# Transposing through memory, and Gram matrices from row products in two of eight chunk pairs

### What does this kernel compute?

```
# layer 0
v = groupnorm(x, 32 groups)
LL, LH, HL, HH = haar_2d(v)            # sums and differences of 2x2 blocks
each band is mixed over channels:  W_band @ band + b_band
x = x + inverse_haar_2d(bands)
# layer 1
v = groupnorm(x, 32 groups)
s = dct1_2d(v)                         # cosine transform over both axes
low  = einsum("bixy,ioxy->boxy", s[:, :, :32, :32], weights1)
high = einsum("bixy,ioxy->boxy", s[:, :, -32:, :32], weights2)
x = x + dct1_2d(low and high in a zero field)
```

### What was edited?

Seven of the eight batches no longer transpose on TensorE. ScalarE copies the transform along w of each chunk into one of four staging buffers and writes it to a scratch tensor in memory (256 KB per chunk); the sync queue, between its input loads, reads it back with rows on the partitions, 4 MB per batch in runs of 256 B, in two halves. The rounds of those batches are 8 + 2, from chunk 6 on. Pairs 1 and 4 of each batch are "plain": VectorE does only the column butterflies, TensorE forms products of even and odd rows in a bank of its own (three per row and s in place of two), ScalarE copies them, and two matmuls merge them into the Gram matrices; the transform along w sums even and odd rows by two matmuls in place of one.

```diff
+PITCH = HP * C + 1024
+PLAIN = (1, 4)
+    a_scr = nc.dram_tensor("a_scr", (B - 1, P, PITCH), F32, kind="Internal").ap()
...
+        def a_rows(b, s, i):
+            at = C * s + MODES * i
+            return (a[b % 2][:, at:at + MODES, :],
+                    a_scr[b, at:at + MODES, 0:HP * C].rearrange("m (r c) -> r m c", c=C))
...
+            def load_turned(b, s):
+                if s == 0:
+                    for i in range(STAGES):
+                        sp.wait_ge(a_stored[i], 16 * (CHUNKS // STAGES) * (b + 1))
+                    if b >= 2:
+                        sp.wait_ge(x_done, rounds_done(b - 2, TURNS + WAVES - 1))
+                for i in range(2):
+                    sp.dma_start(*a_rows(b, s, i)).then_inc(a_in[b % 2][s], 16)
...
                 load(n)
+                if k in (8, 9) and b > 0:
+                    load_turned(b - 1, k - 8)
...
@@ VectorE: butterfly(d)
+                if is_plain(d):
+                    dve.wait_ge(aw_done, 2 * d - 2)
+                    for s, op in enumerate((ALU.add, ALU.subtract)):
+                        ins = dve.tensor_tensor(plain2[d % 2][:, :, s, :, 0:C],
+                                                x[:, :, 0, :].rearrange("p r (j c) -> p r j c", j=2),
+                                                x[:, :, 1, :].rearrange("p r (j c) -> p r j c", j=2), op)
+                    ins.then_inc(hat_ready, 1)
+                    return
...
@@ TensorE
+            def gram_plain(n, z):
...
+                for r in range(CHUNK):
+                    for s in range(2):
+                        even, odd = slice(C * s, C * s + C), slice(C - C * s, 2 * C - C * s)
+                        at = s * (C + 1)
+                        first = opening and r == 0 and s == 0
+                        pe.matmul(ps_both[even, at:at + C + 1], z[:, r, s, 0, 0:C], z[:, r, s, 0, :],
+                                  start=first, stop=False, skip_group_check=True)
+                        ins = pe.matmul(ps_both[odd, at:at + C + 1], z[:, r, s, 1, 0:C], z[:, r, s, 0, :],
+                                        start=first, stop=r == CHUNK - 1, skip_group_check=True)
+                    for s in range(2):
+                        even, at = slice(C * s, C * s + C), s * (C + 1)
+                        ins = pe.matmul(ps_both[even, at:at + C], z[:, r, s, 1, 0:C], z[:, r, s, 1, 0:C],
+                                        start=False, stop=r == CHUNK - 1, skip_group_check=True)
...
@@ along_w(n)
+                if is_plain(n // 2):
+                    for j in range(2):
+                        for s in range(2):
+                            for i in range(2):
+                                q = 2 * s + i
+                                ins = pe.matmul(ps_aw[n % 2][MODES * q:MODES * q + MODES, :],
+                                                tab("minus_dw" if i * j else "dw")[:, s * MODES:(s + 1) * MODES],
+                                                z[:, :, s, j, 0:C], start=j == 0, stop=j == 1, skip_group_check=True)
+                    ins.then_inc(aw_done, 1)
+                    return
...
@@ along_h(b, w)
-                if w == 0:
+                if b < B - 1 and w % 4 == 0:
+                    pe.wait_ge(a_in[b % 2][w // 4], 32 * (b // 2 + 1))
+                elif w == 0:
                     taken(b, TURNS)
...
@@ TensorE's loop over chunks
-                if b > 0 and k < 12:
-                    round_(b - 1, 2 * k)
-                if b > 0 and k in (14, 15):
-                    round_(b - 1, 24 + k - 14)
+                if k == 13 and PLAIN:
+                    merge(b)
+                if b > 0 and k >= 6:
+                    round_(b - 1, TURNS + k - 6)
                 along_w(n)
-                if b > 0 and k < 12:
-                    round_(b - 1, 2 * k + 1)
...
@@ ScalarE: take_w(n)
+                if b < B - 1:
+                    if n >= STAGES:
+                        act.wait_ge(a_stored[n % STAGES], 16 * (n // STAGES))
+                    act.activation(staged[n % STAGES], ps_aw[n % 2][:, :], ACT.Copy).then_inc(aw_read, 1)
+                    act.wait_ge(aw_read, n + 1)
+                    act.dma_start(a_scr[b, :, CHUNK * C * k:CHUNK * C * (k + 1)], staged[n % STAGES])\
+                       .then_inc(a_stored[n % STAGES], 16)
```

More of the change, by code:

```diff
@@ L29 @@
 TURNS, WAVES, MIXES = 16, 8, 2
-ROUNDS = TURNS + WAVES + MIXES
+ROUNDS = WAVES + MIXES
+STAGES = 4
+PITCH = HP * C + 1024
+PLAIN = (1, 4)
 SQ, FO = 3, 3
@@ L39 @@
 for _name, _width in (("ch", H), ("cw", W), ("ident", P), ("id2", C), ("diag", 2 * C), ("gavg0", P), ("gavg1", P),
-                      ("dw", 2 * MODES), ("dh", 2 * K2), ("half", P), ("sign", 2), ("ones", 1), ("msum", 1),
+                      ("dw", 2 * MODES), ("minus_dw", 2 * MODES), ("merge", 2 * P), ("dh", 2 * K2), ("half", P), ("sign", 2), ("ones", 1), ("msum", 1),
                       ("mask", 1), ("eps", 1), ("power", 1)):
@@ L72, in table_of_constants @@
     put("dw", pair[:, :MODES].transpose(2, 0, 1))
+    put("minus_dw", -pair[:, :MODES].transpose(2, 0, 1))
+    eye = np.eye(C)
+    put("merge", np.concatenate([np.block([[eye, eye], [eye, -eye]]), np.block([[eye, -eye], [eye, eye]])], axis=1))
     put("dh", pair.transpose(2, 0, 1))
@@ L138, in build @@
             dcv = first("dcv", [P, 2])
+            both = first("both", [P, 2, C + 1])
             ps_gram = [bank(f"ps_gram{i}", [P, 512]) for i in range(2)]
@@ L142, in build @@
             ps_tiny = bank("ps_tiny", [P, 512])
+            ps_both = bank("ps_both", [P, 512])
         with ExitStack() as stack:
@@ L170, in build @@
                 .rearrange("p (n i c) -> p n i c", i=2, c=C + 1) for i in range(2)]
+        plain2 = [hat2[i][:, :, :, :].rearrange("p (r s) j c -> p r s j c", s=2) for i in range(2)]
+        staged = [wlh3[:, 2 * i:2 * i + 2, :, :].rearrange("p b s m -> p (b s m)") for i in range(STAGES)]
         hat = [hat2[i // 2][:, i % 2 * 16:i % 2 * 16 + 16].rearrange("p (r s) i c -> p r s i c", s=2)
@@ L176, in build @@
         sums1 = ps_tiny[:, 180:182]
-        means = ps_gram[0][:, 256:256 + B]
+        means = ps_gram[0][:, 320:320 + B]
         def tab(name):
@@ L191, in build @@
         gram_copied = sem("gram_copied")
+        both_done = sem("both_done")
+        both_read = sem("both_read")
+        a_stored = [sem(f"a_stored{i}") for i in range(STAGES)]
+        a_in = [[sem(f"a_in{i}{s}") for s in range(2)] for i in range(2)]
         aw_done = sem("aw_done")
@@ L235, in build, with rounds_done, rounds_before, is_plain @@
         stored = [sem(f"stored{i}") for i in range(OUT)]
+        def rounds_done(b, q):
+            return ROUNDS * b + q + 1 - (TURNS if b < B - 1 else 0)
+        def rounds_before(b):
+            return ROUNDS * b
+        def is_plain(pair):
+            return pair % (CHUNKS // 2) in PLAIN
+        def full_pairs(count):
+            return sum(not is_plain(d) for d in range(count))
         def stored_modes(chunk, second):
@@ L272, in load @@
             def load(n):
-                if n >= RAW:
-                    sp.wait_ge(raw_read, n // 2 - 1)
+                if n >= RAW and is_plain(n // 2 - 2):
+                    sp.wait_ge(hat_ready, n // 2 - 1)
+                elif n >= RAW:
+                    sp.wait_ge(raw_read, full_pairs(n // 2 - 1))
                 sp.dma_start(lh[:, n % RAW * CCOLS:(n % RAW + 1) * CCOLS], xt[n, :, :]).then_inc(loaded[n % RAW], 16)
@@ L295, in _ @@
                 load(n)
-            sp.wait_ge(x_done, ROUNDS * (B - 2) + TURNS + WAVES)
+                if k in (8, 9) and b > 0:
+                    load_turned(b - 1, k - 8)
+            sp.wait_ge(x_done, rounds_done(B - 2, TURNS + WAVES - 1))
             for slot in (2, 3):
                 spectral_weights(slot)
-            sp.wait_ge(raw_read, STEPS // 2)
+            sp.wait_ge(raw_read, full_pairs(STEPS // 2))
+            sp.wait_ge(hat_ready, STEPS // 2 - 1)
             for slot in (0, 1):
@@ L308, in _ @@
                 load_modes(chunk)
-            sp.wait_ge(x_done, ROUNDS * (B - 1) + TURNS + WAVES)
+            sp.wait_ge(x_done, rounds_done(B - 1, TURNS + WAVES - 1))
             for slot in (4, 5):
                 spectral_weights(slot)
-            sp.wait_ge(x_done, ROUNDS * B)
+            sp.wait_ge(x_done, rounds_done(B - 1, TURNS + ROUNDS - 1))
             load_modes(2)
@@ L388, in _ @@
             pool.wait_ge(pow1_done, B)
-            pool.wait_ge(x_done, ROUNDS * B)
+            pool.wait_ge(x_done, rounds_done(B - 1, TURNS + ROUNDS - 1))
             clear(2)
@@ L461, in constant_terms @@
                 if b < B - 1:
-                    dve.wait_ge(x_read, ROUNDS * (b + 1))
+                    dve.wait_ge(x_read, rounds_before(b + 1))
                 else:
-                    dve.wait_ge(x_read, ROUNDS * b + ROUNDS // 2)
-                    dve.wait_ge(x_read_dve, ROUNDS // 2)
```

(79 more changed lines are left out.)

### Where does the old version spend its time?

The page is one execution under the profiler, slowest core; times in us unless marked ns, Lnnn a source line. Parts: engine busy times, 40 slices in busy tenths (PEclk is TensorE's granted clock), DMA queues, the critical chain, the costliest instruction groups (busy, mean ns, idle before and its releaser), DMA issues.

```text
span 1469.2 us, 46603 instructions
## 1 busy us (share of the span) xinstructions
PE 1319.2 (90%) x21266; PEld 1015.0 (69%) x21266; DVE 1165.2 (79%) x1445; ACT 486.7 (33%) x816; POOL 347.1 (24%) x156
## 2 busy tenths in 40 slices
PE   3779999999999999986449999999999899999997
PEld 2557676767667676765437777777777677777776
DVE  7999999999999999954116787778777676787786
ACT  0125353525353534431002332333232232233322
POOL 0000000000000000010013444444443343444443
PEclk9999999999999999999768999999999999999999
DMA  6666556655566656498987999999999899999997
GB/s 256 231 228 231 215 216 234 231 220 207 224 245 223 230 210 232 182 374 324 394 276 281 396 399 419 389 414 388 397 387 391 315 381 362 387 403 408 395 417 296
DMA packets 70836, 455.86 MB, mean 310 GB/s; under 512 B 7792, under 2 KB 15088, under 8 KB 19440
## 3 DMA queue, kind: packets, MB, share of 16 engines
q1 hardware_dynamic: 48192, 310.66, 55.8%
q10 hardware_dynamic: 22448, 142.23, 23.8%
HBM read 310.78 MB, written 142.08 MB: 308 GB/s over the span
## 4 chain that ended last, share of the span: by engine, by line
PE 61%; DVE 29%; DMA 5%; issue 3%; ACT 1%; POOL 0%; SPq 0%; DVEq 0%; ACTq 0%; POOLq 0%
PE ps_o L801 32%; DVE lh L500 14%; DVE t L493 13%; PE ps_o L817 10%; PE ps_gram L626 6%; PE ps_h L788 4%; DMA sq<-spec_scr 3%; PE ps_aw L640 3%; PE ps_x L667 2%; PE ps_x L678 2%; PE ps_x L657 2%; PE ps_f L770 1%; DMA lh<-xt 1%; ACT spec L866 1%; DVE ot L588 0%
## 5 line engine op out<-in xcount | busy, mean ns | idle before, releaser
L588 DVE SCALAR_TENSOR_TENSOR ot<-ps_o,bias,hi 128x256 f32<-128x256 f32 (+1 forms) x768 | 381.0, 566 | 165.1 <-ACT hi L923 165.1
L801 PE MATMUL ps_o<-lohi,wlh 128*128 128x256 f32 x2048 | 484.4, 390 | 7.8 <-issue 4.3
L801 PEld LDWEIGHTS ps_o<-lohi,wlh 128*128 128x128 f32 x2048 | 383.9, 192 | 92.4 <-issue 40.8
L394 POOL TENSOR_TENSOR lohi<-xr 128x1024 f32<-128x1024 f32 x128 | 303.9, 2374 | 477.8 <-DVE lohi L578 477.8
L626 PEld LDWEIGHTS ps_gram<-lh 128*64 128x64 f32 x8192 | 259.9, 141 | 107.5 <-DVE lh L500 52.3
L923 ACT ACTIVATE hi<-ps_o,bias 128x256 f32<-128x256 f32 (+1 forms) x384 | 181.9, 545 | 452.1 <-PE ps_o L817 452.1
L626 PE MATMUL ps_gram<-lh 128*64 128x65 f32 x8192 | 278.1, 227 | 59.3 <-DVE lh L500 52.7
L493 DVE TENSOR_TENSOR t<-lh 128x2048 f32<-128x2048 f32 x128 | 287.2, 2284 | 11.7 <-DMA lh<-xt 10.2
L500 DVE TENSOR_TENSOR lh<-t 128x2048 f32<-128x2048 f32 x128 | 287.9, 2292 | 6.5
L364 POOL TENSOR_TENSOR rstd<-var,table 128x1 f32<-128x1 f32 x16 | 37.1, 2316 | 613.6 <-DVE var L419 613.6
L868 ACT ACTIVATE lh<-ps_x 128x512 f32<-128x512 f32 x120 | 132.2, 1101 | 128.3 <-PE ps_x L657 122.1
(11 more groups left out here) (72 smaller groups left out, 360.7 us busy)
## 6 DMA issues: line engine op xcount, KB each, us to landing
lh<-xt SPq DMA_DIRECT2D x128, 1024.0 KB, 6.8
xr<-x SPq DMA_DIRECT2D x128, 1024.0 KB, 9.2
out<-ot ACTq DMA_DIRECT2D x128, 1024.0 KB, 9.3
lh<-weights SPq DMA_DIRECT2D x16, 2048.0 KB, 17.9
f_scr<-fo ACTq DMA_DIRECT2D x15, 256.0 KB, 12.9
spec_scr<-spec SPq DMA_DIRECT2D x7, 512.0 KB, 4.7
sq<-spec_scr SPq DMA_DIRECT2D x16, 224.0 KB, 13.0
f<-f_scr ACTq DMA_DIRECT2D x12, 256.0 KB, 6.4
```

What stands on the lines that cost most here:

```text
L394: pool.tensor_tensor(lohi[n % LOHI][:, 1, :, :], v[:, :, 0, :], v[:, :, 1, :], ALU.subtract).then_inc(hi_ready, 1)
L588: ins = dve.scalar_tensor_tensor(ot[n % OUT][:, r, j, :], ps_o[p % PAIRS][:, at, 0, :], bias3[:, 0, b:b + 1], hi[p % 2][:, at, :], ALU.add ...
L801: ins = pe.matmul(ps_o[p % PAIRS][:, 2 * bank:2 * bank + 2, s, :], wlh3[:, b, s, :], lohi[n % LOHI][:, s, 4 * h + 2 * bank:4 * h + 2 * ban ...
```

### How long did it take before?

| | before |
|---|---|
| time, median of 3 | 1463.27 us (1460.54 to 1464.03) |
| profiled execution | 1471.05 us, span 1469.2 us |
| TensorE busy | 1319.2 us (90%) |
| VectorE busy | 1165.2 us (79%) |
| ScalarE busy | 486.7 us (33%) |
| GpSimd busy | 347.1 us (24%) |
| HBM read, written | 310.78 MB, 142.08 MB |
| first stage | about 0 to 640 us of the span |

### What was predicted before the run?

The prediction took the DMA engines (79 us a batch) and a VectorE wait for input to bound the first stage at about 80 us a batch: 1463 + 14 - 9, about 1468 us, between 1420 and 1530 us.

### Faster or slower?

The kernel now needs 3.3% more time.

The changed kernel takes 1514.67 us (median of 4, 1510.4 to 1518.16), the kernel before 1463.65 us beside it: a ratio of 1.033 (95% interval 1.030 to 1.036), 51 us slower.

What follows compares the result with a forecast made beforehand.

Steps and rivals of the forecast that it cites:

- 66 us of work a batch: First stage, VectorE: loses two of four 2.29 us butterflies in two of eight pairs, 9.2 us, from 75.3 us.
- about 70 us: First stage, TensorE per batch: from 74.8 us, loses 13.6 us of transpositions in seven batches, gains 4.4 and 4.6 us.
- The added matmuls: First stage, TensorE, plain pairs: half as many Gram matmuls again, 4.4 us, and twice the row transforms, 4.6 us a batch.
- 47 + 11 + 21 = 79 us a batch: First stage, DMA engines: 47 us of present work, 11 us writing 4.2 MB, 21 us reading it back.
- The 256 B piece: First stage read-back: each piece between 14.5 and 29 ns, estimated 20, so 1024 per engine take 21 us.
- The first batch: First stage, first batch: VectorE alone binds and nothing is read back, so it gains 9 us.
- the wait for input: First stage: two 10 us read-back bursts between input loads buffered some 18 us ahead; VectorE waits once per batch.
- I expect about 80 us a batch: First stage: batch time with 79 us of DMA work and one VectorE wait for input, against 78 us today.
- 14 us together: First stage, the seven batches with a read-back: each takes 2 us more.
- the forecast 1468 us: Whole kernel: 1463 us before, plus 14 for seven batches, less 9 in the first; the tail keeps its transpositions.
- the stated range: Whole kernel: the time was predicted to lie between 1420 and 1530 us.
- the side given the larger chance: Whole kernel: slower at 0.48, against faster at 0.40 and within 0.3% at 0.12.

### Why was the prediction right, and where its size was off?

The main cause of the 51 us: to transpose through memory, the kernel reads 4 MB a batch back in 256 B runs, within the queue that brings the input. In such runs the 16 DMA engines move only about 220 GB/s, and the input loads behind them come late: VectorE waits 18 us a batch for them. With the same bytes read in 8 KB runs, by as many DMAs at the same places (which leaves out the transposition), the kernel took 1445.7 us in place of 1514.7, and a batch of the first stage 77.0 us in place of 86.9; before it was 77.5. The plain pairs are not the cause: with the memory part alone the kernel took 1533.6 us, with the plain pairs alone 1482.9.

Three things stay open. The 256 B pieces of a partition lie 36 KB apart, the 8 KB run is whole, so that the price of short runs and that of the spacing are one number here. The sync engine was held at its issues only where the runs were 256 B (see the last section), so the rate of the engines and the held issue were not told apart either; that the engines were full during the two bursts (share 1.06 of the 29 us from 272 us on) speaks for the rate. And the read-back was never moved to another queue.

Point by point:

- VectorE, forecast to fall to 66 us of work a batch: 66.6 measured in a batch. Right.
- TensorE, forecast at about 70 us: 72.3, and 70.9 in a batch with 8 KB runs, whose clock stayed at its upper level. The added matmuls were sized at 9.0 us and cost 6.6 in the kernel with the plain pairs alone (81.4 us in place of 74.8).
- The DMA engines, forecast at 47 + 11 + 21 = 79 us a batch: 0.88 x 86.9 = 76.5. The 256 B piece was put at 20 ns and measured at 18.6. Right in kind and size: this work about equals the 77.5 us that a batch took before, so the relief of the other two engines had nowhere to go.
- The first batch, forecast to gain 9 us on VectorE, nothing being read back yet: 6.9 (86.3 to 79.4 us on VectorE); the faster VectorE waited 0.4, 0.5 and 1.1 us for its loads there.
- The step that was mis-sized is the wait for input, in "I expect about 80 us a batch". It was named, once a batch, but priced at a microsecond or so above the DMA work. A batch took 86.9 us, because the bursts are worse than their share of the work: the loads of chunks 9 to 11 stood behind 4 MB, VectorE waited 7.0 and 10.9 us, and once the burst was through, the DMA engines had idle time (0.15 busy from 320 to 325 us) that the input, buffered only four chunks ahead, couldn't use. The seven batches were forecast to lose 14 us together and lost 63 (6.7 to the first store and 56.4 behind it), 49 more.
- The gap between the forecast 1468 us and the measured 1514.7 is 47 us: the 49 of the seven batches, 2 of the first, 7 because the profiled execution of before lay that far above its median, less 12 that came in favour outside the first stage (below), to within rounding.
- Not foreseen: TensorE, starved by the wait, restarts at the lower clock level (0.50 granted, 3.74 us for Gram products that take 2.02), about 2 us of the batch that was read.
- Not foreseen either: in the profiled executions the stretch between the last spectrum and the third stage grew by 11.9 us, and the third stage, with the same code, took 24 us less (730.9 to 706.9). In all six kernels of the experiments the third stage took 705 to 720 us. In the kernel before, with the DMA engines 0.93 to 1.00 busy, it moved 354 to 396 GB/s in the three windows of 100 us from 938 us on, the changed kernel 410 to 414 in those from 1006 us on. Why the unchanged stage ran slower there was not settled, neither why the stretch ahead of it grew; together they are 12 us in favour of the change and don't touch the cause above. Part of the 24 us may be no more than that one execution of before, as it lay 7 us above its median.

The time stayed inside the stated range, 1420 to 1530 us, and on the side given the larger chance. Both owe something to luck: the range was 110 us wide, slower had 0.48 against 0.40 for faster, and without the 12 us in favour from outside the first stage the kernel would have come to about 1527 us. The mechanism (DMA work as large as a batch, and a wait for input behind the bursts) was foreseen; the size of the wait was not.

Neither half of the change could use what it freed: with the plain pairs alone TensorE is full (81.4 of 82 us), with the memory path in place VectorE waits for the bursts. Of the loss of 9.4 us a batch, the length of the runs accounts for 9.9 (8 KB runs in place of 256 B), the place of the four DMAs for 3.2 (spread over eight loads at 256 B runs); the two overlap, since long runs make short bursts.

### What carries over to other kernels?

Before work is moved from a full engine to DMAs that look 60% busy, price it in pieces, not in bytes: by the rates measured here, some 220 and 412 GB/s, 4 MB in 256 B runs take the time of nearly 8 MB in 8 KB runs, and they filled what looked free. A burst in the queue of a shallow prefetch costs more than its work; compare its length with the time that the buffers bridge (here two bursts of 13 to 15 us, the load in between included, against four chunks, some 18 us). And when two engines are level, taking work from one to the other pays only if a third has room for what goes off both.

### What did the runs show of the hardware?

- The sync engine is held at the issue of a DMA while short runs stand before it in its queue. In the changed kernel, the issue of a 1 MB input load took 0.43 us in the median and up to 6.1 us behind the read-back, that of a read-back DMA 3.4 us in the median and 9.3 at most. Full DMA engines alone did not do this: with 8 KB runs, at a DMA share of 1.01 from 254 to 281 us, no issue of a read-back took more than 1.3 us and none of an input load more than 1.8. With the 256 B read-back spread in eight DMAs of 512 KB, the issue of one took 0.44 us in the median, but the hold passed to the input loads behind them, up to 7.6 us. The issues of the read-back in the changed kernel and with 8 KB runs, then of the input loads with the spread read-back (min/median/max in ns):

```profile
L324 SPq DMA_DIRECT2D lh<-a_scr x28: 680/3363/9333, 99.2 to 637.8; - x28
...
L324 SPq DMA_DIRECT2D lh<-a_scr x28: 323/478/1272, 98.1 to 566.8; - x28
...
L310 SPq DMA_DIRECT2D lh<-xt x128: 327/514/7582, 0.7 to 644.8; - x128
```

- By the packets counted in the page, the read-back in four DMAs went in pieces of about 1 KB (28672 more packets between 512 B and 2 KB than before, for 28 DMAs of 1 MB), in eight DMAs at the same two places in pieces under 512 B (115136 more than in the changed kernel). Time was the same in both, 86.9 and 87.0 us a batch, so the 256 B run sets the price and not the packet that the profile counts.
